# Adjacency product on TensorE: high halves ahead of low ones, and a fifth tile in the lent bank

### What is the reference?

```python
def _L0_gnn_ref(x, Coefficient2, A):
    def adjacent_mat(adj):
        adj = adj + jnp.eye(adj.shape[0], dtype=adj.dtype)
        deg = jnp.sum(adj, axis=1)
        dinv = jnp.where(deg > 0, deg ** (-0.5), 0.0).astype(adj.dtype)
        return dinv[:, None] * adj * dinv[None, :]
    adj = adjacent_mat((A_c + A_c.T) * 0.5)
    y = Coefficient2 @ adj
    y = y @ x
    return y
...
x = _layernorm(x + _L0_gnn_ref(x, adj, adj), axis=-1)
x = _layernorm(x + _L1_gnn_ref(x, adj, ...), axis=-1)   # attention along given edges
x = _layernorm(x + _L2_gnn_ref(x, adj, ...), axis=-1)   # quantised weights, adj @ support
x = _layernorm(x + _L3_gnn_ref(x, adj, ...), axis=-1)   # masked attention, softmax, relu
```

### What does the change do?

Behind the first block, each block's seven high products are issued as soon as its pattern and its high half are there, and then the seven low ones, which wait for the low half. Before, both products of a tile followed each other, and all waited for the low half. In the last block the seven tiles are now released during the seven low products. The fillers serve five tiles (7 to 11) instead of four (7 to 10), with 2, 4, 7, 10 and 13 steps, 36 in all, instead of 5, 8, 10 and 10, 33 in all. The remaining steps of these tiles in `product` become 14, 12, 9, 6 and 3, where they were 11, 8, 6, 6 and 16. The fifth partial sum lies in `qbuf`; tile 11 now also gets the addition of L808. The number of matmuls in all is the same.

```diff
--- before.py
+++ after.py
@@ -53,10 +53,11 @@
 
 RESIDENT = 7
 
-FILLERS = (((7, 0, 2, 1), (7, 2, 3, 2), (7, 3, 4, 3), (7, 4, 5, 4)),
-           ((8, 0, 3, 5), (8, 3, 6, 6), (8, 6, 8, 7)),
-           ((9, 0, 2, 8), (9, 2, 5, 9), (9, 5, 7, 10), (9, 7, 10, 11)),
-           ((10, 0, 2, 12), (10, 2, 5, 13), (10, 5, 10, 14)))
+FILLERS = (((7, 0, 2, 1),),
+           ((8, 0, 2, 2), (8, 2, 4, 3)),
+           ((9, 0, 2, 4), (9, 2, 5, 5), (9, 5, 7, 6)),
+           ((10, 0, 3, 7), (10, 3, 5, 8), (10, 5, 8, 9), (10, 8, 10, 10)),
+           ((11, 0, 3, 11), (11, 3, 5, 12), (11, 5, 8, 13), (11, 8, 13, 14)))
 
 T_BANKS, CI_BANK = (4, 5), 2
 
@@ -197,7 +198,6 @@
     pair_b = flat[:, T * N + 2 * T * D:T * N + 4 * T * D].rearrange("p (k h d) -> p k h d", h=2, d=D)
     v1, v2, v3 = pair_a, pair_b, pair_a
     unread, fourth = (pair_b[:, 4 * b:4 * b + 4].rearrange("p k h d -> p (k h d)").bitcast(FP32) for b in range(2))
-    part_sum = [pair_b[:, 8 + n].rearrange("p h d -> p (h d)").bitcast(FP32) for n in range(len(FILLERS))]
     fillers = {job[0][0]: (n, job[-1][2]) for n, job in enumerate(FILLERS)}
     qT = [pair_a[:, T - 2 + b, 0, :].rearrange("p (k c) -> p k c", c=P) for b in range(2)]
 
@@ -209,6 +209,7 @@
     wraw = pair_b[:, T - K4:T].rearrange("p k h d -> p (k h d)").bitcast(FP32).rearrange("p (k d) -> p k d", d=D)
     hbuf = [carve(57344 + 2048 * b, [D], FP32) for b in range(2)]
     qbuf, sbuf = carve(61440, [D], FP32), carve(63488, [D], FP32)
+    part_sum = [pair_b[:, 8 + n].rearrange("p h d -> p (h d)").bitcast(FP32) for n in range(T - K4 - 8)] + [qbuf]
     r_row = carve(65536, [N], FP32)
     wq8 = carve(73728, [K4, D], FP16)
     ident_f, r_turned = carve(73728, [P], FP32), carve(74240, [P], FP32)[0:T, :]
@@ -1412,14 +1413,14 @@
             for k in range(T):
                 if k == 0:
                     first_block()
-                pe.wait_ge(S("v1_low"), k + 1)
-                for j in range(RESIDENT if k else 0):
-                    for h in range(2):
+                for h in range(2 if k else 0):
+                    pe.wait_ge(S("B_made"), k + 1)
+                    pe.wait_ge(S(("v1_high", "v1_low")[h]), k + 1)
+                    for j in range(RESIDENT):
                         last = pe.matmul(psum[:, j, :], B[:, k, j * P:(j + 1) * P], v1[:, k, h, :],
-                                         start=(k == 0 and h == 0), stop=(k == T - 1 and h == 1),
-                                         skip_group_check=True)
-                    if k == T - 1:
-                        last.then_inc(S("p1_done"), 1)
+                                         start=False, stop=(k == T - 1 and h == 1), skip_group_check=True)
+                        if k == T - 1 and h == 1:
+                            last.then_inc(S("p1_done"), 1)
                 for n, job in enumerate(FILLERS):
                     for i, first, end, at in job:
                         if at == k:
```

### What does the profiler show before the change?

One profiled execution on the slowest core, in us unless ns is written; L12 is line 12 of the kernel. 1 busy time (PEld: TensorE's weight loads), 2 busy tenths in 40 slices (PEclk: granted clock), 3 DMA queues, 4 the chain that ended last, 5 costly groups with the idle time before them and its releaser, 6 DMA issues.

```text
span 374.7 us, 5556 instructions; the slowest of 8 cores (373.0 to 374.7 us)
## 1 busy us (share of the span) xinstructions
PE 361.6 (96%) x2090; PEld 181.6 (48%) x2090; DVE 274.2 (73%) x556; ACT 169.5 (45%) x228; POOL 74.8 (20%) x139
## 2 busy tenths in 40 slices
PE   7798999999999999999999999999999999999994
PEld 5433444444444444444444444554455757555542
DVE  1676765569978848799988777896578867497684
ACT  3665666533251624556654354413445355352440
POOL 6223222310000012021211121101147333101001
PEclk9999999999999999999999999999999999999999
DMA  6999999990035466768545303003557831000001
GB/s 161 335 327 341 343 340 319 328 307 1 2 105 196 157 196 115 200 148 225 154 109 151 109 28 142 28 30 141 181 157 227 308 140 30 1 2 0 2 1 57
DMA packets 16349, 57.54 MB, mean 154 GB/s; under 512 B 2217, under 2 KB 3009, under 8 KB 13250
## 3 DMA queue, kind: packets, MB, share of 16 engines
q1 hardware_dynamic: 12530, 45.12, 39.3%
q0 software_dynamic: 1344, 7.87, 6.3%
q10 hardware_dynamic: 2448, 4.20, 2.9%
HBM read 52.45 MB, written 4.73 MB: 153 GB/s over the span
## 4 chain that ended last, share of the span: by engine, by line
PE 63%; DVE 5%; ACT 2%; DMA 2%; POOL 2%; issue 1%; ACTq 0%; POOLq 0%; DVEq 0%
PE psum L1437 33%; PE psum L1537 11%; PE psum L1470 4%; PE psum L1624 3%; DMA arena<-in_adj 2%; PE psum L1662 1%; PE psum L1587 1%; PE psum L1598 1%; PE psum L1676 1%; PE psum L1554 1%; PE psum L1575 1%; PE psum L1462 1%; PE psum L1767 1%; POOL small L542 1%; PE psum L1752 1%
## 5 line engine op out<-in xcount | busy, mean ns | idle before, releaser
L1437 PE MATMUL psum<-big 128*128 128x512 f16 x734 | 163.3, 379 | 0.0
L1437 PEld LDWEIGHTS psum<-big 128*128 128x128 f16 x734 | 71.0, 98 | 81.9
L1537 PE MATMUL psum<-big 128*128 128x512 f16 x256 | 58.7, 379 | 0.0
L1418 PE MATMUL psum<-big 128*128 128x512 f16 x210 | 47.8, 379 | 3.8 <-DVE big L790 3.8
L1537 PEld LDWEIGHTS psum<-big 128*128 128x128 f16 x256 | 24.2, 98 | 25.8
L1418 PEld LDWEIGHTS psum<-big 128*128 128x128 f16 x210 | 19.9, 98 | 30.4 <-DVE big L790 7.9
L494 POOL TENSOR_SCALAR small<-small 128x1 f32<-128x1 f32 x16 | 9.3, 584 | 117.8 <-DVE small L924 117.8
L611 ACT ACTIVATE arena<-psum,small 128x512 f32<-128x512 f32 x16 | 11.0, 688 | 46.4 <-PE psum L1470 46.4
L790 DVE SCALAR_TENSOR_TENSOR big<-arena,small,big 128x512 f16<-128x512 f32 x16 | 12.0, 752 | 22.4 <-ACT big L569 22.4
L575 ACT ACTIVATE big<-arena,small 128x512 f16<-128x512 f32 x16 | 11.4, 720 | 35.5 <-DVE arena L810 27.1
L582 ACT ACTIVATE arena<-arena,small 128x2048 f32<-128x2048 f32 (+15 forms) x16 | 19.1, 1193 | 11.2 <-DVE arena L877 11.2
(11 more groups left out here) (263 smaller groups left out, 502.0 us busy)
## 6 DMA issues: line engine op xcount, KB each, us to landing
arena<-in_adj SPq DMA_DIRECT2D x12, 1024.0 KB, 12.4
arena<-in_x SPq DMA_DIRECT2D x16, 256.0 KB, 12.6
big<-in_adj SPq DMA_DIRECT2D x4, 1024.0 KB, 12.2
x_scratch<-arena ACTq DMA_DIRECT2D x16, 256.0 KB, 5.0
arena<-in_adj SPq DMA_DIRECT2D x3, 512.0 KB, 6.8
arena<-row_scratch SPq DMA_DIRECT2D x1, 1024.0 KB, 14.7
arena<-in_adjT SPq DMA_DIRECT2D x1, 1024.0 KB, 14.9
big<-in_L_w SPq DMA_DIRECT2D x1, 1024.0 KB, 15.6
```

The lines of the kernel that those rows point to most:

```text
L1418: last = pe.matmul(psum[:, j, :], B[:, k, j * P:(j + 1) * P], v1[:, k, h, :], start=(k == 0 and h == 0), stop=(k == T - 1 and h == 1), ski ...
L1437: last = pe.matmul(psum[:, bank(s), :], B[:, k, i * P:(i + 1) * P], v[:, k, h, :], start=(k == first and h == 0), stop=(k == T - 1 and h = ...
L1537: last = pe.matmul(psum[:, bank(THIRD + t), :], b_turned(t, k), v3[:, k, h, :], start=(k == 0 and h == 0), stop=(k == T - 1 and h == 1), s ...
```

### How fast was the old version?

| what | number |
|---|---|
| median of 3 runs | 378.1 us (377.91 to 378.18) |
| the profiled execution | 377.69 us |
| its span, first to last instruction, slowest core (core 3) | 374.7 us |
| spans of the 8 cores | 373.0 to 374.7 us |
| granted TensorE clock, mean of each core | 0.995 to 1.000 |
| TensorE (PE) busy in the span | 361.6 us (96%) |
| VectorE (DVE) busy in the span | 274.2 us (73%) |
| DMA's busy share, 30 to 40 us and 90 to 100 us | 1.00 and 0.00 |
| L1418, resident tiles: 210 matmuls | 47.8 us busy, 3.8 us idle before them |
| L1395, fillers: 66 matmuls | 16.5 us busy |
| L1437, the remaining steps of this product, and the next product: 734 matmuls | 163.3 us busy |

### What did the forecast say?

The prediction took TensorE to bound the kernel: 2.6 us ahead after the blocks, less a 1.6 us wait for the variance operand, about 1.0 us arriving at the end, giving 377.1 us, range 375.9 to 378.0 us.

### What happened to the run time?

Run time stayed within half a per cent, up by 0.46%.

The changed kernel takes 379.78 us (median of 5 runs, 379.31 to 380.32) against 378.1 us of the kernel before in the same comparison: a ratio of 1.0046 with a 95% interval of 1.0036 to 1.0057. It is slower by 1.7 us. In some executions of the kernel before, and in one of ten in two of the experiments, one die ran at a lower mean clock and the time was 15 to 28 us longer; ratios and intervals leave these out, medians don't.

A forecast was written before the change was run, and what follows sets the result against it.

The forecast's parts named there:

- The blocks start on the high half, and TensorE gets ahead: Resident blocks: block 1 starts at 17.42 instead of 18.32 us; 1.3 us earlier end plus three steps put TensorE 2.6 us ahead.
- TensorE waits for the weights' variance: Small variance matmul after tile 11: TensorE arrives at about 99.4 us, VectorE's operand at about 101.0 us, 1.6 us standing still.
- Tile 12 starts 1.0 us earlier: After the variance matmul: tile 12 starts at about 101.4 us instead of 102.40 us.
- From there everything hangs on TensorE's product, so about 1.0 us arrives at the end: From tile 12 to the end: TensorE's product sets the time, so about 1.0 of the 2.6 us is gained.
- The strongest way to the other side: Tile 0's release and VectorE's fifth copy 1.5 us late: tile 12 at 102.9 us, time 378.6 us; no own chance given.

### Why was the prediction wrong?

The main cause of the slowdown isn't in the product at all. It is TensorE's last branch, which jumps over code that isn't needed (a second attempt, never executed here). It took 0.39 us before and 3.3 to 3.8 us after, because the change put 29 more waits into what TensorE executes and so moved the branch from instruction 4270 to 4299. The kernel before with 29 satisfied waits (on something long done) in TensorE's second product, nothing else changed, went from 378.99 to 381.34 us with a branch of 2.7 to 3.9 us. The changed kernel with 32 waits more had a branch of 0.4 us and a ratio of 1.0014 instead of 1.0046. The place of the target plays no part: moved in either kernel by code that is never executed, it left times and branch as they were.

What the branch is worth is less sharp. The waits in these two runs cost nothing that shows, as the product that holds them takes 127.8 to 128.1 us with them and without. The first pair gives 2.35 us (2.5 us by its ratio), the second 0.85 us by how far each lies above its own chip's kernel before (1.2 us by the ratios). The traces give the third number: 3.05 us more in the branch, mean of eight cores, less the 1.4 us by which the part outside the span shrinks, 1.65 us. So it is 0.9 to 2.5 us, and the estimate from the traces is about as much as the kernel lost. The 0.8 us by which tile 12 started earlier went to the half clock, which the point below tells.

That the branch waits for code is shown by the packets of some 16 KB on DMA queue q8, which brings one per some 260 TensorE instructions. In all 32 traces with a slow branch (four kernels) one such packet starts 0.2 to 1.6 us behind the branch's start, and the branch ends 1.34 to 1.47 us behind that packet's end. In all 32 traces with a fast one (four kernels) no packet starts during the branch; the last one before it is 8 to 22 us old. The Trainium skill, "Runtime: NRT & Kernel Launch", section "Instruction fetch mechanics", says that code comes in blocks of 16 KiB, or 256 instructions, and that a taken branch whose target isn't held makes the engine wait for a DMA fetch. The traces agree with the block's size and with such a wait.

Why the code isn't there in time hangs on the branch's place, by 29 or 32 instructions; the reason is argued, not shown. Up to the branch's end 16 packets came at 4270 and 17 at 4299 and 4331, as if the edge of a block lay between 4270 and 4299. At 4299 the 17th starts only with the branch, at 4331 it starts 8 us ahead of it. That the fetch of the target begins when the engine enters the branch's own block would fit this, but where the edge lies and what each packet holds wasn't measured.

Point by point:

- **The blocks start on the high half, and TensorE gets ahead.** Right. The idle time before the resident tiles fell from 3.6 to 1.4 us in the mean of eight cores. By the forecast the blocks, three steps more among them, ended 1.3 us earlier. Measured from the first block's start, in the mean of eight cores, it is 66.51 instead of 67.95 us, 1.4 us. At the variance's matmul TensorE was 3.1 us ahead and not 2.6 us; 0.27 us of this is that the kernel before also waited for the weights' mean (at 94.98 us), where the forecast saw no wait.
- **TensorE waits for the weights' variance.** Right, and undersized: 1.6 us forecast, 2.15 us measured on every core. VectorE's chain hangs on the first released tile and moved by 0.24 us (0.3 us forecast).
- **Tile 12 starts 1.0 us earlier.** Nearly right: 0.84 us in the mean of eight cores, counted from the first block (88.21 instead of 89.05 us).
- **"From there everything hangs on TensorE's product, so about 1.0 us arrives at the end."** This is the step that failed, twice: the clock behind the stand-still and the branch at the end were both put at nothing. First, the stand-still was priced only as the time it takes. Behind it, four of eight cores ran at 0.50 of the clock (1.2 instead of 2.4 GHz) for 3.4 us, and 160 matmuls took 36.26 instead of 34.57 us. On the other four the step held: from the first block to the last branch they took 359.3 us, 1.1 us less than the mean before (360.5 us), and the four with the half clock 361.5 us. The slowest core sets the time, so the lead was spent: the latest core reached the last branch at 374.23 us, against 374.34 us before. With the variance's matmul one tile later there was neither gap nor half clock, and the changed kernel went from 380.15 (with never executed code added, as in both of these runs) to 377.8 us. Second, the end of the program was taken as fixed, and TensorE's last branch grew from 0.39 to 3.3 us or more.
- **The strongest way to the other side.** It was that the operand comes later. It didn't: it came 87.90 us behind the first block's start in the mean of eight cores, instead of 88.14 us. The slower time came by ways that the forecast didn't list.

The idea itself holds. With both losses taken away (the variance's matmul behind tile 12, and 32 satisfied waits to move the branch) the changed order ran 377.05 us against 378.99 us of the kernel before on the same chip, a gain of 1.9 us. In the traces the lead arrives nearly whole: from the first block to the last branch it is 360.5 us before, 357.8 us with the variance's matmul moved alone and 358.1 us with both, in the mean of eight cores.

### What carries over to other kernels?

When a change adds or removes instructions, waits included, look at the last rows of every engine's queue as well as at the work: here one branch took 0.4 us or 3.3 us and more by where it lies in the stream, and 29 instructions decided it. If the span grows while the engines reach its last rows no later, suspect this, look for a code packet that starts inside the branch, and test it with satisfied waits alone. And when an engine gets ahead, follow it to its next wait: 2.15 us of stand-still cost another 1.7 us through the clock on half of the cores. Moving the small side product behind the next tile took both away.

### What did the runs show of the hardware?

- Behind a stand-still of 2.14 to 2.17 us TensorE's clock fell to half for 3.4 us in 13 of 24 traces (4 of 8 cores in the changed kernel, 4 of 8 with never executed code added, 5 of 8 with 32 waits). In the 40 traces without this stand-still none fell there. The cores that kept the clock had the same gap. The Trainium skill, "TensorE: Matmul & The Clock Gate", section "Part 1: The HAM clock gate (the "warmup" mystery)", gives the gate two states, half and all of the pulses. The traces agree: the granted clock is 0.50 or 1.00 (0.78 and 0.87 are stretches that hold both).
- In all 64 traces no other level than half and full appears. Outside the start (18 to 23 us), the stretch behind the gap and the end (from 368 us), it is full.
- A half clock can be free. Core 4 of the kernel before had it around 20 us, while the rows were still arriving, and still started tile 12 89.27 us behind its first block, like the others (mean 89.05 us).
- A branch whose code isn't there waits for it: the packet of code starts about 1 us behind the branch's start and takes 0.9 to 1.5 us, and the branch ends 1.3 to 1.5 us behind the packet's end, 2.7 to 4.1 us in all. Where no packet starts during it, the same branch takes 0.38 to 0.49 us.
- What lies outside the span changes with the branch: 2.9 to 3.8 us in every run with the fast one, 1.5 to 1.9 us in every run with the slow one.
- 29 or 32 satisfied waits among TensorE's matmuls cost nothing that shows: 127.9 and 127.8 us for the product that holds them, 128.1 and 128.0 us without them.
